# Adjacency blocks without edge products are split into high and low parts and multiplied in three single passes; nine weights arrive packed by head

## The diff under test

For the 12 plain blocks ScalarE writes a copy rounded to FP32R (`a_high`), GpSimd subtracts it from the block (`a_low`), and TensorE adds up x_high·high, x_high·low and x_low·high, each a single pass. `xn` is split in the same way once per group. The parts stand in two alternating places in buffers that group 3's keys and queries take later, so those ones of the keys are written late by a DMA (`late_ones`). A block's buffer is free when `a_low` is done. Nine 128x128 block-diagonal weights arrive as 32 columns each and are spread by ScalarE (`expand`) into a tile that GpSimd has zeroed. The own rows are stored after the last block load. Some small tiles are placed in dead buffers, and the planner's numbers are all new.

```diff
+BY_HEAD = ("k", "v", "q", "fc1", "fc2", "centre")
+N_BY_HEAD = NE + 5
+SPLIT = [n for n, (g, first) in enumerate(LOADS) if first // GT < g]
+PARTS_RING = 2
+LOW_VECTOR = frozenset()
...
-    add(("rest_w",), "SP", 0.75 * MB, [("acc", 0, 2)], rank=0.6)
+    add(("rest_w",), "SP", 0.52 * MB, [("acc", 0, 2)], rank=0.6)
...
-            after.append(acc_of(n - BLOCK_RING))
+            after.append(freed(n - BLOCK_RING))
...
+    add(("expand",), "ACT", 1.9, [("rest_w",)])
...
-        add(("own", g), "SP", 0.0, [("x1", g)])
+        add(("own", g), "SP", 0.0, [("x1", g), ("block", len(LOADS) - 1), ("strip", strip_load(len(EDGES) - 1))] + before("own"))
...
+    for q in range(NG - 1):
+        add(("x_high", q), "ACT", 0.62, [("xn", q), ("xn_b", q)])
+        add(("x_low", q), "POOL", 1.5, [("x_high", q)], shared=True)
+    for k, n in enumerate(SPLIT):
+        after = [("block", n)] + ([acc_of(SPLIT[k - PARTS_RING])] if k >= PARTS_RING else [])
+        after += [("key_ones", NH - 1)] + ([("a_high", SPLIT[k - 1])] if k else [])
+        add(("a_high", n), "ACT", 1.0, after)
...
+            add(low_of(n), "POOL", 2.4, [("a_high", n)] + ([low_of(SPLIT[k - 1])] if k else []), shared=True)
...
-        add(acc_of(n), "PE", (8 * GW, 0.02), after, claim=ACC_BANK[g] if acc_of(n)[2] == 0 else None)
+        if n in SPLIT:
+            after += [low_of(n), ("x_low", first // GT)]
+        add(acc_of(n), "PE", ((6 if n in SPLIT else 8) * GW, 0.02), after, claim=ACC_BANK[g] if acc_of(n)[2] == 0 else None)
...
+        x_parts = sb("x_parts", [P, 2, (NG - 1) * GT, H], F32R)
+        a_part = sb("a_part", [P, BLOCK_TILES, GW], F32R)
...
+            if k % PARTS_RING:
+                return keys[:, 0:2, GW * LATE:S], keys[:, 2:4, GW * LATE:S]
+            return queries[:, LATE].rearrange("p (a h) i e q -> p a (h i e q)", a=2), a_part[:]
...
+                elif kind == "a_low":
+                    n = name[1]
+                    high, low = parts_of(SPLIT.index(n))
+                    pool.wait_ge(s["a_high"], nth("a_high", n))
+                    pool.tensor_tensor(low, blocks[:, n % BLOCK_RING, :, :], high.bitcast(F32), ALU.subtract).then_inc(s["a_low"], 1)
...
+                elif kind == "expand":
+                    act.wait_ge(consts, 4)
+                    act.wait_ge(by_head_in, 16)
+                    for h in range(NH):
+                        rows = slice(D * h, D * h + D)
+                        last = act.activation(whole[rows, :, rows], compact()[rows], ACT.Copy)
+                    last.then_inc(s["expand"], 1)
...
+                elif kind == "a_high":
...
+                    act.activation(parts_of(k)[0], blocks[:, n % BLOCK_RING, :, :], ACT.Copy).then_inc(s["a_high"], 1)
...
                     for j in range(BLOCK_TILES):
-                        last = pe.matmul(bank[:], xn[:, first + j, :], blocks[:, n % BLOCK_RING, j, :],
-                                         start=i == 0 and j == 0, stop=i == BLOCKS - 1 and j == BLOCK_TILES - 1)
+                        opens, closes = i == 0 and j == 0, i == BLOCKS - 1 and j == BLOCK_TILES - 1
+                        if n in SPLIT:
+                            high, low = (part[:, j] for part in parts_of(SPLIT.index(n)))
+                            pe.matmul(bank[:], x_parts[:, 0, first + j, :], high, start=opens, stop=False)
+                            pe.matmul(bank[:], x_parts[:, 0, first + j, :], low, start=False, stop=False)
+                            last = pe.matmul(bank[:], x_parts[:, 1, first + j, :], high, start=False, stop=closes)
+                        else:
+                            last = pe.matmul(bank[:], xn[:, first + j, :], blocks[:, n % BLOCK_RING, j, :], start=opens, stop=closes)
```

More of the change, by code:

```diff
@@ L167, in edge_cols, with low_of, freed @@
     return slice(P * (j - GT * g) if j // GT == g else 0, GW)
+SPLIT = [n for n, (g, first) in enumerate(LOADS) if first // GT < g]
+PARTS_RING = 2
+LOW_VECTOR = frozenset()
+def low_of(n):
+    return ("a_low_v" if n in LOW_VECTOR else "a_low"), n
+def freed(n):
+    return low_of(n) if n in SPLIT else acc_of(n)
 DIAG_AT = [0, GW, 2 * GW - P, 3 * GW - 3 * P]
@@ L186 @@
 RANKS = {
[L187 to L192, removed]
@@ L203 @@
[L203 to L208, removed]
@@ L209 @@
[L209 to L214, removed]
@@ new lines @@
+    "x_high": (293.32, 40.21, -169.36, 1), "x_low": (119.61, -222.11, 300.89, 1), "late_ones": (116.55, 1, 1, 1),
+    "expand": (147.68, 1, 1, 1), "warm": (114.1, -205.75, 290.39, 33.51),
+    "key_ones": (-568.71, 213.23, -213.71, -131.39), "masks": (-131.88, 1, 1, 1),
+    "stats1": (244.16, 76.01, 64.76, -10.4), "rstd": (327.91, -275.68, 838.12, 152.53),
+    "refine": (-60.74, 269.02, 324.61, 242.61), "xn": (33.73, 265.28, -314.24, 572.03),
+    "xn_b": (205.33, 303.81, -351.34, 86.95), "bias": (259.94, 188.5, 173.16, 120.75),
@@ new lines @@
+    "turn": (-40.41, 5.26, 285.95, 424.08), "xnT": (242.98, 61.42, 97.75, 51.75),
+    "zero": (144.89, -283.87, -68.01, -617.49), "cols": (-164.87, 286.73, -1251.73, 88.58),
+    "edge_sum": (213.12, 63.01, 225.86, 770.08), "nbr": (216.75, 215.33, -283.3, 53.73),
+    "base": (2843.65, 167.29, -136.23, 221.03), "edge_w": (-355.58, 605.75, 19.93, 366.98),
[4 rows of a table added]
+    "features": (-182.37, 73.86, 114.76, 177), "sxT": (-127.99, 214.26, 216.43, 235.85),
+    "keys": (729.3, 103.77, 17.78, 97.63), "queries": (-10.8, 590.81, -57.67, 234.2),
@@ new lines @@
+    "hi_k": (289.88, 430.88, 253.52, 466.15), "lo_k": (-395.42, -199.42, 325.28, 563.5),
+    "hi_q": (3204.45, 281.3, 452.64, -122.25), "lo_q": (163.41, -726.4, 3165.31, 353.08),
+    "values": (166.11, -111.05, 114.28, 2305.52), "v": (209.05, 163.21, 175.82, 504.51),
+    "own": (40.04, -39.71, -508, 9.53), "own_back": (-84.69, -294.18, 128.55, 101.25),
+    "acc": (-542.39, -546.01, 2843.65, 3282.59), "edge": (-143.48, -310.39, 300.03, 19.07),
+    "col_sum": (-116.19, 53.43, -67.25, 74.92), "chunk": (-317.31, -229.6, 884.09, -89.01),
@@ new lines @@
+    "cmax": (17.07, 259.34, 136.09, -254.15), "row_max": (-108.04, -330.2, -276.36, 28.14),
+    "turn_max": (15.35, 63.41, -133.54, -640.61), "max_rows": (233.2, 77.4, 99.94, -148.85),
+    "scores": (612.92, 1179.33, -232.65, -757.66), "exp": (-287.99, 202.44, 197.81, -205.08),
+    "pv": (230.09, 301.48, -225.95, -509.36), "add_pair": (-301.68, -172.82, 605.1, -29.39),
+    "add_quad": (149.28, 256.52, 254.96, 32.56), "pair_v": (-494.18, -52.25, -241.1, -64.71),
+    "quad_v": (286.45, 322.72, -9.28, -84.33), "sums": (-51.55, -321.17, -185.78, 157.88),
@@ new lines @@
+    "row_sums": (-54.85, -394.76, 3085.23, 51.86), "early": (44.42, 147.28, 151.58, 49.08),
+    "sum_turn": (-37.39, 422.35, -12.53, 108.06), "logits": (-9.34, 232.53, 35.02, -405.76),
+    "mix_turn": (116.16, 3.95, 230.98, 84.87), "gate_shift": (-212.37, 790.87, -216.52, -564.21),
+    "gate_exp": (-26.91, 100.88, -288.56, 259.95), "shared": (-125.98, 37.96, -39.84, 34.84),
[3 rows of a table added]
+    "fxT": (139.98, 284.84, 6.59, -271.62), "nonzero": (169.28, -77.52, -284.99, 436.91),
[4 rows of a table added]
+    "out_exp": (-167.35, 184.32, -71.46, -794.18), "result": (153.21, 97.16, -39.92, 333.48),
@@ new lines @@
+    "store": (-625.76, 167.36, 40.56, 502.5), "turn_over": (3161.55, 224.34, -54.33, 231.85),
+    "resid": (-90.59, -215.76, -40.01, 214.59), "fc_m": (-82.19, 610.33, -144.36, -376.21),
+    "back_x": (159.45, 877.98, -97.04, 290.61), "back_y": (285.99, -153.94, -19.36, 308.78),
+    "back_g": (-136.49, 282.16, 162.24, 145.3), "sum2": (544.01, -333.28, 141.9, 9.59),
+    "refine2": (-247.98, 149.2, 394.05, 0.02), "out_max": (-4.35, 88.3, -75.37, 307.16),
+    "kept": (-61.44, 122.4, -20.77, -197.02), "weigh": (-16.79, 234.17, -47.93, 2344.04),
@@ L234 @@
+    "centre_g": (98.99, 109.98, -165.03, 163.44), "gate_g": (-103.5, -43.57, 147.68, -97.91),
+    "gate_c": (343.37, 218.53, -87.2, 223.08), "gate_cg": (-10.81, -202.64, 393.28, -60.62),
 }
@@ L236 @@
 BUMPS = {
[L237 to L244, removed]
+    ("warm", 1): -27.9, ("warm", 2): 125.5, ("key_ones", 0): -196.0, ("refine", 0): -216.8, ("group", 0): 57.7,
+    ("refine", 4): -364.1, ("base", 1): -187.7, ("hi_k", 1, 2): -37.2, ("v", 1): -204.6, ("x1", 2): -15.5,
+    ("refine", 6): -85.6, ("lo_k", 2, 0): -113.4, ("hi_k", 3, 3): 71.1, ("a_high", 22): -27.4, ("acc", 3, 4): -158.7,
+    ("chunk", 6): 55.4, ("turn_max", 0, 1): -134.0, ("cmax", 9): 173.9, ("cmax", 11): 51.3, ("chunk", 15): -242.6,
+    ("cmax", 34): 351.4, ("max_rows", 2, 0): 35.8, ("chunk", 64): -341.5, ("cmax", 67): 223.5,
+    ("turn_max", 3, 1): 123.1, ("scores", 2): -148.6, ("scores", 11): 15.4, ("exp", 12): -128.9,
+    ("scores", 15): -2360.0, ("scores", 24): -135.4, ("scores", 39): 84.0, ("scores", 46): 55.2,
+    ("scores", 48): 125.0, ("scores", 49): -30.8, ("exp", 55): -15.3, ("scores", 60): 96.6, ("exp", 60): 2.1,
```

(102 more changed lines are left out.)

79 lines of the change are left out of this document (35 added, 44 removed), and 22 rows, old and new, of the table RANKS.

## The program it belongs to

```python
# S = 2048 tokens, H = 128, NH = NE = 4, d = 32; adj is 2048 x 2048, fp32
xn = layernorm(x)
nbr = adj @ xn                                   # the large product
edge = einsum('ij,ji->i', adj, adj)              # the edge products
x1 = x + concat(xn, nbr, edge) @ gnn_weight + gnn_bias
# feed-forward part: causal attention in 4 groups of 512 tokens, per head n and expert e
sx = hl(layernorm(x1)); q, k, v = wq[n, e] sx, wk[n] sx, wv[n] sx
att = softmax(q k^T * sqrt(d) + causal); qkv = att v
mixed = sum over e of gate * qkv                 # gate: softmax over experts
hn = layernorm(mixed + resid)
h = fc2(relu(fc1(hn)))                           # per head, the same 32 x 32 weights
out = x1 + gated layernorm(h + hn)
```

## Baseline

| | |
|---|---|
| median of 3 timed runs | 215.58 us (214.46 to 216.29) |
| the profiled execution's own time | 217.76 us |
| its span, slowest core (all cores 212.4 to 216.0) | 216.0 us |
| TensorE matmul busy | 202.2 us, 94% |
| VectorE busy | 154.5 us, 72% |
| ScalarE busy | 111.8 us, 52% |
| GpSimd busy | 41.6 us, 19% |
| mean granted TensorE clock, core 5 | 0.984 |
| HBM read | 28.19 MB |
| weights, two loads | 320.0 and 837.5 KB |

### One profiled run, no edit

How to read it: one execution, slowest core, us unless ns; L and a number is a source line. 1 busy time by engine, 2 the same in 40 slices (tenths; PEclk the granted TensorE clock), 3 DMA queues, 4 the chain that set the end, 5 groups by cost and what they waited for, 6 DMA issues and landing times.

```text
span 216.0 us, 4045 instructions; the slowest of 8 cores (212.4 to 216.0 us)
## 1 busy us (share of the span) xinstructions
PE 202.2 (94%) x1355; PEld 118.8 (55%) x1355; DVE 154.5 (72%) x441; ACT 111.8 (52%) x235; POOL 41.6 (19%) x41
## 2 busy tenths in 40 slices
PE   5899899989999999999999999999999999999970
PEld 2344344544436545576554686757577776676440
DVE  2369974465767883579877888798768786996734
ACT  8931121251791437943159846699474779442111
POOL 3005330010000000200000306651497830000000
PEclk9999999999999999999999999999699999999996
DMA  5999999999999926994000000000000000000000
GB/s 112 275 311 313 321 344 321 289 310 327 325 333 326 324 92 155 299 306 160 3 0 2 0 6 15 5 0 0 3 0 3 2 3 0 3 3 15 0 0 12
DMA packets 10564, 28.72 MB, mean 133 GB/s; under 512 B 1200, under 2 KB 2096, under 8 KB 10544
## 3 DMA queue, kind: packets, MB, share of 16 engines
q1 hardware_dynamic: 10544, 28.46, 42.0%
HBM read 28.19 MB, written 0.26 MB: 132 GB/s over the span
## 4 chain that ended last, share of the span: by engine, by line
PE 67%; SPq 12%; DMA 9%; DVE 6%; ACT 3%; issue 2%; DVEq 0%; ACTq 0%
PE bank_A L1342 18%; DMA blocks<-adj_turned 9%; SPq L836 6%; PE bank_O L1455 5%; PE bank_S L1421 4%; SPq L826 4%; PE bank_A L1442 3%; PE bank_E L1442 3%; PE bank_O L1471 3%; PE bank_E L1356 2%; PE bank_S L1442 2%; PE bank_A L1421 2%; PE bank_M L1421 2%; DVE probs L803 2%; PE bank_M L1455 1%
## 5 line engine op out<-in xcount | busy, mean ns | idle before, releaser
L1342 PE MATMUL bank_A<-blocks,xn 128*128 128x512 f32 x128 | 61.5, 602 | 2.4 <-DMA blocks<-adj_turned 1.7
L1342 PEld LDWEIGHTS bank_A<-blocks,xn 128*128 128x128 f32 x128 | 22.6, 189 | 24.8 <-issue 20.2
L803 POOL TENSOR_TENSOR probs<-probs 128x768 f32<-128x768 f32 (+3 forms) x12 | 18.5, 1549 | 86.4 <-PE bank_O L1455 85.9
L994 DVE TENSOR_REDUCE chunk_max<-bank_S 128x1 f32<-128x512 f32 (+1 forms) x39 | 24.4, 625 | 9.6 <-PE bank_S L1421 9.3
L1421 PE MATMUL bank_S<-keys,queries 96*128 96x512 f32 (+1 forms) x39 | 19.0, 486 | 0.0
L945 DVE CUSTOM_DVE_ANT_0 strips<-strips,blocks 128x512 f32<-128x512 f32 (+3 forms) x24 | 14.3, 605 | 3.8 <-DMA strips<-adj_rows 3.1
L803 POOL TENSOR_TENSOR blocks<-blocks 128x1024 f32<-128x1024 f32 x6 | 14.2, 2379 | 9.4 <-PE bank_O L1455 8.8
L1310 PE MATMUL bank_S<-ident_bf 128*128 128x512 bf16 x48 | 13.5, 426 | 2.2 <-POOL ident_bf L865 2.2
L1225 ACT ACTIVATE keys<-bank_S 32x512 fp32r<-32x512 f32 x24 | 14.1, 589 | 1.5 <-PE bank_S L1393 1.1
L945 DVE CUSTOM_DVE_ANT_0 probs<-probs,blocks 128x512 f32<-128x512 f32 (+3 forms) x16 | 11.1, 708 | 5.2 <-DMA probs<-adj_rows 5.1
L994 DVE TENSOR_REDUCE chunk_max<-bank_A 128x1 f32<-128x512 f32 (+1 forms) x20 | 12.4, 631 | 2.5 <-PE bank_A L1421 2.4
(11 more groups left out here) (291 smaller groups left out, 416.8 us busy)
## 6 DMA issues: line engine op xcount, KB each, us to landing
blocks<-adj_turned SPq DMA_DIRECT2D x32, 512.0 KB, 14.2
strips<-adj_rows SPq DMA_DIRECT2D x12, 256.0 KB, 14.2
probs<-adj_rows SPq DMA_DIRECT2D x12, 256.0 KB, 14.8
strips<-adj_diagonal SPq DMA_DIRECT2D x3, 640.0 KB, 9.9
x<-x_tokens SPq DMA_DIRECT2D x4, 256.0 KB, 10.5
pack<-weights SPq DMA_DIRECT2D x1, 837.5 KB, 18.8
probs<-adj_diagonal SPq DMA_DIRECT2D x1, 640.0 KB, 16.1
pack<-weights SPq DMA_DIRECT2D x1, 320.0 KB, 11.9
```

The costliest lines, as they stand in the source:

```text
L803: last = engine.tensor_tensor(total, total, prob_view(other, strip, many), ALU.add)
L994: dve.reduce_max(chunk_max[:, g, 2 * h + half, c:c + 1], bank_of("chunk", i)[:, 0:cols], AX).then_inc(s["cmax"], 1)
L1342: last = pe.matmul(bank[:], xn[:, first + j, :], blocks[:, n % BLOCK_RING, j, :], start=i == 0 and j == 0, stop=i == BLOCKS - 1 and j == B ...
```

## On the chip

The kernel needs nearly the same time, 0.38% more.

| | before | after |
|---|---|---|
| median of 20 timed runs each | 216.11 us | 216.76 us |
| ratio, 95% interval | | 1.0038 (1.0021 to 1.0055) |
| the profiled execution's own time | 217.76 us | 216.78 us |
| its span, slowest core (all cores) | 216.0 (212.4 to 216.0) | 215.0 (211.7 to 215.0) |
| TensorE matmul busy | 202.2 us | 199.2 us |

What follows compares the result with a forecast made beforehand. Transfers were taken to bound the kernel until about 65 us, then TensorE to the closing stage: 215.6 - 4.6 (cheaper product) - 1 (packed weights) + 1.5 (helpers and order), about 211.5 us, 207.5 to 216 in 8 of 10 cases.

Steps and rivals of the forecast that it cites:

- The new order: Changed order of work: no size of its own, only a share of the 1.5 us given back.
- Transfers bound the first 65 us, and packed weights give back 1 us there: Until about 65 us: 0.44 MB less to load at 325 GB/s is 1.4 us, counted as 1.
- All 12 blocks are multiplied behind that, where TensorE sets the pace: From about 65 us to the closing stage: TensorE bounds, so a shorter matmul counts for all 12 split blocks.
- The saving is 4.1 to 5.1 us: TensorE's 12 split blocks: 1.38 or 1.29 us each in place of 1.72, saving 0.34 to 0.43 us a block.
- I give back 1.5 us for helpers and order: GpSimd subtractions (29 us) and ScalarE copies (14 us) have room; queued exponentials, edge products and new order cost 1.5 us.
- Copy plus subtraction stand before each product: Before each split block's product: 3.6 us of copy plus subtraction, only two pairs of buffers; within the 1.5 us.
- The strongest way to the other side: the subtractions slow VectorE, TensorE starves and its clock falls: Late score maxima and rows x1; a third of 29 us on the path, about 219 us; over 1% slower: 0.11.

## Looking back

### Why the prediction was wrong

Forecast was 211.5 us, 4.1 us faster; the change made it 0.4% slower, 0.8 us (ratio 1.0038, 1.0021 to 1.0055).

The main cause of the outcome: getting the cheaper product costs as much as it saves. With the product of the 12 plain blocks put back to fp32 and all else of the change kept, the kernel took 4.5 us more than the kernel before (3.7 to 5.3); the three single passes in place of fp32 take 3.6 us (2.7 to 4.5) of this back, and 0.8 us are left. The forecast had 0.5 us in place of the 4.5 (1.5 for helpers and order, less 1 for the packed weights) and 4.6 in place of the 3.6. So 4 of the 5 us by which it missed lie in what it gave back.

The largest part that was shown by itself are the 12 subtractions on GpSimd: with each cut to one column, the kernel took 2.1 us less (1.4 to 2.8). The new order with the rest of the change costs 1.0 us (0.4 to 1.7), the 12 copies on ScalarE some 0.5 us, which is not clear of zero; in the old order the same cheap product is worth 2.7 us. That -2.7 + 2.1 + 1.0 + 0.5 comes to the measured 0.8 us, but for rounding, is no check, as the four are steps that lead from the one kernel to the other.

- "Transfers bound the first 65 us, and packed weights give back 1 us there": the 1 us held. With the nine weights loaded whole again the kernel took 1.6 us more (0.3 to 2.9), and TensorE waited 2.6 us for blocks between 40 and 60 us in place of 0.6.
- "All 12 blocks are multiplied behind that, where TensorE sets the pace": not quite. In the kernel before two of them begin at 59.54 and 61.60 us on core 1. That a shorter product counts held in direction: with fp32 products put back in the new order, the kernel took 3.6 us more.
- "The saving is 4.1 to 5.1 us", of which I took 4.6: too large. The measured step is 1.40 us a block against 1.72, so 12 blocks spare 3.8 us; the 5.1 came from six eighths of 1.72 us, 1.29 us, and no block was seen to take so little. The kernel before, with the product cut to 1.40 us a block by leaving out columns and nothing else changed, was 2.7 us faster (2.4 to 3.1), so in the old order not all of it passes on. An estimate of the 1.1 us that are missing: the two blocks before 65 us are worth 0.6 us, and TensorE stood 0.5 us for keys that VectorE writes. Further savings pass on still less, as VectorE is close behind: in the changed kernel, a further 11.2 us of passes taken away gave only 2.2 us, with VectorE busy for 24.00 of 25 us from 105 to 130 us and TensorE waiting 3.4 us for its score maxima.
- "I give back 1.5 us for helpers and order": this is the step that failed. With the gain of the packed weights set apart, helpers and order cost about 5 to 6 us (4.5 + 1.6, or 2.1 + 0.5 + 1.0 + 1.6), known to little better than 1.5 us. The step rested on GpSimd and ScalarE having room, which they have; what it left out of the sum is whom they disturb. A subtraction of 2.4 us on GpSimd holds VectorE: one operation with a median of 347 ns took 2458 ns, and an edge product 1.79 us in place of 0.69, and on every core TensorE then stood 1.0 to 1.1 us for a score maximum. With the subtractions cut to one column the first of these took 352 ns at most and TensorE did not stand.
- "Copy plus subtraction stand before each product" was named as part of the 1.5 us and came true in small: on five of eight cores TensorE waited 0.3 to 1.0 us for a subtraction's result, between 60 and 130 us, and on none once the subtractions were cut. How the 2.1 us divide between this wait and the hold on VectorE was not run.
- "The strongest way to the other side: the subtractions slow VectorE, TensorE starves and its clock falls": the right mechanism, with the wrong size. It was priced at a third of 29 us and thus set aside as unlikely (its sum, with 9.7 us in place of the 1.5, is 219.7 us and not 219); at 2.1 us it is no rival to the forecast but a term that belongs in the sum. Of the clock little is seen: on core 1 it stayed at 1.00, the full clock, through the stand of 1.0 us, and its mean over all cores and the 20 timed runs is 0.987, against 0.990 in the 21 runs of the kernel before beside the experiments. By the cores of the profiled execution, 212.0 us at 0.997 and 215.0 us at 0.978, these 0.003 would be 0.5 us, an estimate; that the change lowered the clock is not shown.
- The new order was put at nothing by itself. With product, copies and subtractions made equally cheap, the new kernel is 1.0 us slower (0.4 to 1.7) than the old one, although it carries the packed weights, which bring about 1.6 us. What the order alone costs was not run; by these two numbers it is some 2.6 us, with an uncertainty of about 1.5 us. The traces show one part: on core 1, group 0's first matmul for score maxima starts at 68.8 us in place of 59.3, and with copies and subtractions cut VectorE is busy for 20.44 of 25 us from 80 to 105 us, against 16.96 before. As TensorE is busy for 25.00 us there in both, that this is what costs the time is argued, not shown.

### What to carry to other kernels

Work that is moved onto an engine with room is not free if it holds something that a busier engine needs. Look at which operations of the busier engine would stand beside the helper, how long one is held (here up to 2.1 us), and whether the engine that sets the pace waits behind it; here 28 us of such work cost 2.1 us. Where TensorE is busy for 25 of 25 us, look at the second fullest engine before counting a saving in full: here 3.8 us added cost 3.6, while 11.2 us taken away gave 2.2. A change that needs a new order of work pays for that order too; measure the old order with the new price, by leaving out some columns, before building the rest, and the new order with the old price as well.

### What the runs showed of the hardware

- A GpSimd subtraction of 128x1024 in SBUF (2.34 to 2.41 us) and VectorE operations with two SBUF inputs were not seen to run side by side: 347 ns became 2458 ns, 0.69 us became 1.79 us. A score maximum, which reads PSUM, kept its 0.69 us (79.69) beside the subtraction begun at 79.40 us.
- Single FP32R passes over 512 columns, with 128x128 weights newly loaded for each, step on in 0.23 us in a row of six. Two fp32 matmuls of the same shape take 1.72 us, so three single passes cost 0.81 of one fp32 product and not the 0.75 (6 to 8) by which the kernel's planner prices them.
